# Attention and mixture-of-experts kernel on eight cores: inputs laid out in contiguous DRAM pieces, and tile 1's products with the context accumulated in one set of PSUM columns

## The chip, the cores and the metric

The kernel runs on the 8 cores of one Trainium2 chip. Every core computes 256 of the 2048 tokens and gets its own copy of all weights and of the whole context, so the cores exchange nothing. The metric is the device time in microseconds of the slowest core. PE is TensorE (PEld its weight loads), DVE is VectorE, ACT is ScalarE, POOL is GpSimd, and SP is SyncE, which here does nothing but issue loads and stores.

## The reference

One gated cross-attention block, then two rounds of a mixture of six experts with two shared experts. What matters here is the attention:

```python
x = x + tanh(g_xattn) * attention(layernorm(x), ctx)     # x: 2048 x 256, ctx: 1601 x 192

q = xn @ Wq + bq;  k = ctx @ Wk + bk;  v = ctx @ Wv + bv
attn = softmax(q @ k.T / sqrt(32))                        # one softmax over 1601 keys
out  = attn @ v @ Wo + bo
...
x = x + tanh(g_ffn) * experts(layernorm(x))               # two rounds, experts of 256 x 256 matrices
```

All inputs are float32, and the kernel keeps nearly that precision by writing each operand as a high part (rounded to float32r) and a low part (what the rounding left), and by multiplying high with high, low with high and high with low.

## The kernel before, in words

A core's 256 tokens are two tiles of 128 (t = 0, 1). The values are never formed: the probabilities are multiplied with the context itself (1601 rows of 192, padded to 13 blocks of 128 rows), and a product of Wv and Wo, made on the chip by `value_weights`, is applied afterwards. The order of all work is written out by hand, one program for each engine.

**Loads.** SP issues them one behind another (L356 to L383): tile 0 of x, two of the four attention matrices, four blocks of the transposed context (`y_raw`), three parts of the context's rows (`yn_raw`), the other two attention matrices, then 22 expert and shared matrices (`w_raw`, L382) of 128 x 512 in the order of `SPLIT_ORDER`. ACT's queue loads tile 1 of x and the small constants (`small_in`, L505). In DRAM, `w_att`, `w_ffn`, `ctxT` and `ctx` each have 128 rows, one for each partition, and a load takes a piece out of every row: 2 KB out of 8 KB (`w_att`), 2 KB out of 44 KB (`w_ffn`), 3.1 KB out of 12.5 KB (`ctxT`), and 2.3 to 4.5 KB out of 9.75 KB (`ctx`).

**Start.** DVE and POOL normalise x, PE transposes it (L1008), ACT copies half of the turned tile (L510), and PE makes q (L1019) and the folded keys (L1029). ACT's copy stands in its queue behind two tiny operations on `small_in` (L507, L508), which wait for that load.

**Scores and probabilities.** 40 products of 400 columns make the scores (L1062), ACT takes the exponent (L542), PE transposes the probabilities in blocks of 128 x 128 (L1087), ACT casts the blocks to their high part `pT_hi` (L548), and DVE subtracts to get the low part `pT_lo` (L728). Between these, ACT casts the first two matrices of the experts (`sets_high(0, 2)`, L502), which wait for their loads and stand ahead of tile 1's casts in ACT's queue.

**The products with the context** (`value_product`, L1089 to L1107, four groups of 2, 4, 3 and 4 blocks for each tile). The tensor `yn` holds each block's high rows and low rows side by side. One product with `pT_hi` as the stationary operand passes over both, 384 columns (L1100): columns 0 to 191 collect high with high, columns 192 to 383 high with low. One product with `pT_lo` over the high rows, 192 columns (L1104), adds into columns 0 to 191. Each product loads its own stationary operand.

**The scaling** (`values`, L742 to L753). DVE scales columns 192 to 383 by the softmax's sum and the gate into `u_low` (L749), waits for that, then scales columns 0 to 191 and adds `u_low` (L752). The result u is turned by PE (`value_transposes`, L1114), cast by ACT (L552) and by DVE (`values_low`, L757), and multiplied with the folded output matrix (`attention_out`, six products at L979).

**Around tile 1's end** PE runs: tile 1's products with the context, `attention_out(0)`, `value_transposes(1)`, the input added (L1121), `attention_out(1)`, 14 products on constant data that keep the array busy (L999), and the turned tiles of the next stage (L1140). DVE runs there: `gate_scale(1)`, `values(1)`, `residual(0)` (L763) and `statistics(0)` (L768), which wait for `attention_out(0)`, `values_low(1)`, and then the rest of the normalisation.

Of the kernel before, what the change touches and what calls it, by code (L numbers as in the profile page):

```python
# [16 lines left out]
F32 = mybir.dt.float32  # L17
# [130 lines left out]
def build(nc, x, ctxT, ctx, w_att, b_o, w_ffn, small, b_down, norm_rows, out):  # L148
    with ExitStack() as stack:
# [54 lines left out]
        u_low = at("u_low", [P, TILES, D], F32, place[0])  # L204
# [148 lines left out]
        def _(sp):  # L353
# [3 lines left out]
            def attention_weights(n):  # L357
                sp.dma_start(wa[:, ATT_PARTS[n]], w_att[:, ATT_PARTS[n]]).then_inc(ld_wa[n], 16)

            def context_block(b):  # L360
                lo, hi = SB[b]
                sp.dma_start(y_raw[:, 2 * lo:2 * hi], ctxT[:, 2 * lo:2 * hi]).then_inc(ld_y[b], 16)
# [7 lines left out]
            for h in range(len(YN_PART)):  # L370
                sp.dma_start(yn_part(yn_raw[:, :, LO, :], h), yn_part(ctx, h)).then_inc(ld_yn[h], 16)
# [4 lines left out]
            for n, (s, m) in enumerate(SPLIT_ORDER):  # L376
                if n == BD_BEHIND:
                    sp.dma_start(bd_raw[:], b_down).then_inc(ld_bd, 16)
                if n == FIRST_LATE:
                    sp.wait_ge(s_mm, TILES * len(SB))  # L380
                first = (sum(WMATS[:s]) + m) * MAT
                sp.dma_start(w_raw[s][:, mat(m)], w_ffn[:, first:first + MAT]).then_inc(ld_w[s][m], 16)  # L382
# [280 lines left out]
        def _(dve):  # L663
# [79 lines left out]
            def values(t):  # L743

                dve.wait_ge(u_mm, t + 1)
                dve.wait_ge(gate_done, t + 1)
                if t == 0:
                    dve.wait_ge(u_const, 1)
                nc.vector.tensor_scalar(u_low[:, t, 0:DC], ps[:, U_BANK[t], DC:2 * DC], scale_out[:, t:t + 1], None,  # L749
                                        ALU.mult).then_inc(u_part, 1)  # L750
                dve.wait_ge(u_part, t + 1)
                nc.vector.scalar_tensor_tensor(out=u32[:, t, 0:DC], in0=ps[:, U_BANK[t], 0:DC], scalar=scale_out[:, t:t + 1],  # L752
                                               in1=u_low[:, t, 0:DC], op0=ALU.mult, op1=ALU.add).then_inc(u_dve, 1)  # L753
# [221 lines left out]
        def _(pe):  # L975
# [114 lines left out]
            def value_product(t, i):  # L1090
# [8 lines left out]
                for kb in TGRP[i]:  # L1099
                    nc.tensor.matmul(ps[:, U_BANK[t], 0:2 * DC], pT_hi[t][:, kb * P:kb * P + P],  # L1100
                                     yn[:, kb, :, :].rearrange("p h d -> p (h d)"), start=(kb == 0), stop=False)
# [234 lines left out]
```

## Time and profile before

| what | us |
|---|---|
| three timed runs | 117.98, 127.80, 130.28 (median 127.80) |
| the profiled execution | 117.93 |
| span of its slowest core (core 2) | 116.0 |
| spans of its eight cores | 114.6 to 116.0 |
| what lies around the span (117.93 - 116.0) | 1.9 |

A span runs from a core's first to its last instruction. The page prints core 1 (span 115.7); the answers of the trace used below are of core 2 unless they name another. A piece of the chain of waits shows what released the next step, with its start and its length in microseconds. A row of a timeline has the start, the length, the engine, the line, the operation, what is written and read, the shape, the count, and in brackets the idle time before it with what ended it. The length of a group of products includes the time in which the last one drains out of the array, so the rate of products is read from one start to the next or from the chain.

### The profile page before, as it was taken

How to read it: one execution, taken by the hardware profiler on the slowest of the kernel's cores; microseconds unless marked ns; L12 is line 12 of the kernel's file. 1: busy time of each engine (PE TensorE's matmuls, PEld its weight loads, DVE VectorE, ACT ScalarE, POOL GpSimd, SP SyncE). 2: the span in 40 equal slices, each digit the busy share in tenths (PEclk: the TensorE clock that was granted, in tenths of full speed). 3: DMA queues.
4: the chain of work that ended last, by engine and by line, in shares of the span. 5: the costliest groups of instructions: out<-in, count | busy, mean ns of one | idle time of the engine just before them, and what ended most of it. 6: DMA issues, size and time to landing. Idle time of an engine off the chain costs nothing.

```text
span 115.7 us, 2348 instructions; the slowest of 8 cores (114.6 to 116.0 us)
## 1 busy us (share of the span) xinstructions
PE 109.0 (94%) x811; PEld 105.4 (91%) x811; DVE 84.1 (73%) x211; ACT 70.2 (61%) x160; POOL 47.0 (41%) x60
## 2 busy tenths in 40 slices
PE   5999999999999999999999999999999999999940
PEld 5978999899988899999999999969999999999930
DVE  0626997836757549859997898654987799578892
ACT  4117967887478967897369665323567764555530
POOL 7650049849077999955484227210000000000230
PEclk9999998888899999999999999999999999999998
DMA  2899999999998300000000000000000000000002
GB/s 87 198 267 312 312 244 260 342 326 261 288 303 308 117 0 0 0 0 6 3 0 0 6 0 0 0 0 6 3 0 0 0 6 0 3 0 0 0 0 91
DMA packets 7053, 10.84 MB, mean 94 GB/s; under 512 B 769, under 2 KB 3074, under 8 KB 7042
## 3 DMA queue, kind: packets, MB, share of 16 engines
q1 hardware_dynamic: 6754, 10.52, 30.7%
q10 hardware_dynamic: 288, 0.17, 0.5%
q8 instruction: 6, 0.10, 0.4%
q14 instruction: 5, 0.04, 0.1%
HBM read 10.43 MB, written 0.26 MB: 92 GB/s over the span
## 4 chain that ended last, share of the span: by engine, by line
PE 85%; DVE 4%; DMA 2%; ACT 2%; issue 2%; POOL 1%; POOLq 1%; DVEq 0%; ACTq 0%
PE ps L979 54%; PE ps L1062 7%; PE ps L1100 5%; PE ps L999 4%; PE ps L1087 3%; PE ps L1104 3%; DMA x_in<-x 2%; PE ps L1040 2%; PE ps L1029 2%; PE ps L1019 2%; PE ps L1140 1%; DVE acc L924 1%; DVE bn L668 1%; ACT xT_hi L585 1%; ACT a_hi L616 1%
## 5 line engine op out<-in xcount | busy, mean ns | idle before, releaser
L454 POOL TENSOR_TENSOR w_lo<-w_raw,w_hi 128x512 fp32r<-128x512 f32 x22 | 28.5, 1320 | 14.4 <-ACT w_hi L502 10.0
L824 DVE SCALAR_TENSOR_TENSOR h_lo<-ps,small_in,h_hi 128x256 fp32r<-128x256 f32 x32 | 14.0, 479 | 10.4 <-ACT h_hi L597 10.3
L597 ACT ACTIVATE h_hi<-ps,small_in 128x256 fp32r<-128x256 f32 x32 | 13.5, 476 | 7.4 <-PE ps L979 7.3
L979 PE MATMUL ps<-xT_hi,w_hi 128*128 128x256 f32 x64 | 17.0, 288 | 0.3 <-ACT xT_hi L585 0.2
L605 ACT ACTIVATE sg<-ps,small_in 128x256 f32<-128x256 f32 x32 | 13.5, 475 | 5.8 <-PE ps L979 5.7
L979 PE MATMUL ps<-h_hi,w_hi 128*128 128x256 f32 x64 | 16.7, 284 | 0.0
L979 PE MATMUL ps<-xT_hi,w_lo 128*128 128x256 f32 x64 | 16.7, 282 | 0.0
L979 PE MATMUL ps<-h_hi,w_lo 128*128 128x256 f32 x64 | 16.5, 280 | 0.0
L480 POOL TENSOR_TENSOR a_lo<-aa,a_hi 128x256 fp32r<-128x256 f32 x2 | 1.5, 744 | 33.4 <-ACT a_hi L616 33.4
L979 PE MATMUL ps<-w_hi,a_hi 128*128 128x256 f32 x56 | 14.5, 280 | 0.0
L979 PE MATMUL ps<-w_lo,a_hi 128*128 128x256 f32 x56 | 14.4, 280 | 0.0
L836 DVE SCALAR_TENSOR_TENSOR aa<-ps,small_in,sg 128x256 f32<-128x256 f32 x28 | 12.2, 478 | 1.6 <-ACT sg L605 1.5
L979 PE MATMUL ps<-xT_lo,w_hi 128*128 128x256 f32 x64 | 12.9, 283 | 0.0
L502 ACT CAST w_hi<-w_raw 128x512 fp32r<-128x512 f32 x22 | 12.8, 623 | 0.0
L979 PE MATMUL ps<-h_lo,w_hi 128*128 128x256 f32 x64 | 12.7, 279 | 0.0
L979 PEld LDWEIGHTS ps<-xT_hi,w_hi 128*128 128x128 f32 x64 | 12.2, 190 | 0.5 <-ACT xT_hi L585 0.5
L622 ACT CAST a_hi<-aa 128x512 fp32r<-128x512 f32 x12 | 7.5, 623 | 8.1 <-DVE aa L836 7.6
L979 PEld LDWEIGHTS ps<-xT_hi,w_lo 128*128 128x128 f32 x64 | 12.2, 190 | 0.0
L979 PEld LDWEIGHTS ps<-h_hi,w_lo 128*128 128x128 f32 x64 | 12.1, 189 | 0.0
L979 PEld LDWEIGHTS ps<-h_hi,w_hi 128*128 128x128 f32 x64 | 12.1, 189 | 0.0
L999 PE MATMUL ps<-warm_rows 128*128 128x256 f32 x63 | 10.9, 334 | 1.2 <-DVE warm_rows L664 1.2
L979 PE MATMUL ps<-w_hi,a_lo 128*128 128x256 f32 x56 | 11.2, 281 | 0.0
(144 smaller groups left out, 241.6 us busy)
## 6 DMA issues: line engine op xcount, KB each, us to landing
w_raw<-w_ffn SPq DMA_DIRECT2D x22, 256.0 KB, 10.3
y_raw<-ctxT SPq DMA_DIRECT2D x3, 400.0 KB, 7.7
wa<-w_att SPq DMA_DIRECT2D x4, 256.0 KB, 8.2
yn_raw<-ctx SPq DMA_DIRECT2D x1, 576.0 KB, 9.9
y_raw<-ctxT SPq DMA_DIRECT2D x1, 402.0 KB, 9.1
yn_raw<-ctx SPq DMA_DIRECT2D x1, 384.0 KB, 10.7
yn_raw<-ctx SPq DMA_DIRECT2D x1, 288.0 KB, 10.1
w_rows<-norm_rows SPq DMA_DIRECT2D x1, 256.0 KB, 11.0
```

What stands on the lines that cost most here:

```text
L454: nc.gpsimd.tensor_tensor(w_lo[s][:, mat(m)], w_raw[s][:, mat(m)], f(w_hi[s][:, mat(m)]), ALU.subtract).then_inc(w_split_lo[s], 1)
L502: nc.scalar.copy(w_hi[s][:, mat(m)], w_raw[s][:, mat(m)]).then_inc(w_split_hi[s], 1)
L597: nc.scalar.activation(h_hi[:, n % 2, c, :], ps[:, H_BANKS[n % 3], c * TOK:c * TOK + TOK], ACT.Identity, bias=colp[:, BU + C * k + c:BU + ...
L605: nc.scalar.activation(sg[:, n % 2, c, :], ps[:, G_BANKS[n % 2], c * TOK:c * TOK + TOK], ACT.Silu, bias=colp[:, BG + C * k + c:BG + C * k ...
L622: nc.scalar.copy(a_hi[:, m % 3], aa[:, m % 2]).then_inc(a_act, C)
L824: nc.vector.scalar_tensor_tensor(out=h_lo[:, n % 2, c, :], in0=ps[:, H_BANKS[n % 3], c * TOK:c * TOK + TOK], scalar=colp[:, BU + C * k + c ...
L836: nc.vector.scalar_tensor_tensor(out=dst, in0=ps[:, H_BANKS[n % 3], c * TOK:c * TOK + TOK], scalar=colp[:, BU + C * k + c:BU + C * k + c + 1],
L979: last = nc.tensor.matmul(dst, left, right, start=(start and i == 0), stop=(stop and i == len(pairs) - 1))
L999: nc.tensor.matmul(ps[:, bank, 0:WARM], warm_rows[:, 0:P], warm_rows[:], start=True, stop=True)
L1062: m = nc.tensor.matmul(ps[:, SCORE[t][b], 0:hi - lo], zt[:, left, t * P:t * P + P], yk[:, right, lo:hi], start=(n == 0), stop=(n == EE))
L1087: m = nc.tensor.transpose(ps[:, SCORE[t][i], n * P:n * P + P], prob[t][:, kb * P:kb * P + P], ident[:])
L1100: nc.tensor.matmul(ps[:, U_BANK[t], 0:2 * DC], pT_hi[t][:, kb * P:kb * P + P], yn[:, kb, :, :].rearrange("p h d -> p (h d)"), start=(kb == ...
```

## The change

Four arrays are packed anew on the host, so that the bytes of one load lie side by side in DRAM; the number of loads, their order, their sizes and their places in SBUF stay. In `value_product`, tile 1's 13 products of 384 columns become 26 of 192 columns: for each block one over the high rows and one over the low rows with the same stationary operand, both into columns 0 to 191, which then hold the whole sum. In `values`, tile 1's two steps on DVE become one scaling. Tile 0 stays as it was.

```diff
-        u_low = at("u_low", [P, TILES, D], F32, place[0])
+        u_low = at("u_low", [P, D], F32, place[0])
...
-                sp.dma_start(wa[:, ATT_PARTS[n]], w_att[:, ATT_PARTS[n]]).then_inc(ld_wa[n], 16)
+                sp.dma_start(wa[:, ATT_PARTS[n]], w_att[n * P:n * P + P, :]).then_inc(ld_wa[n], 16)
...
-                sp.dma_start(y_raw[:, 2 * lo:2 * hi], ctxT[:, 2 * lo:2 * hi]).then_inc(ld_y[b], 16)
+                block = ctxT[2 * lo * P:2 * hi * P].rearrange("(p n) -> p n", p=P)
+                sp.dma_start(y_raw[:, 2 * lo:2 * hi], block).then_inc(ld_y[b], 16)
...
-                sp.dma_start(yn_part(yn_raw[:, :, LO, :], h), yn_part(ctx, h)).then_inc(ld_yn[h], 16)
+                lo, hi = YN_PART[h][0] * P * DC, (YN_PART[h][-1] + 1) * P * DC
+                part = ctx[lo:hi].rearrange("(p k d) -> p k d", p=P, d=DC)
+                sp.dma_start(yn_part(yn_raw[:, :, LO, :], h), part).then_inc(ld_yn[h], 16)
...
-                first = (sum(WMATS[:s]) + m) * MAT
-                sp.dma_start(w_raw[s][:, mat(m)], w_ffn[:, first:first + MAT]).then_inc(ld_w[s][m], 16)
+                first = (sum(WMATS[:s]) + m) * P
+                sp.dma_start(w_raw[s][:, mat(m)], w_ffn[first:first + P, :]).then_inc(ld_w[s][m], 16)
...
-                nc.vector.tensor_scalar(u_low[:, t, 0:DC], ps[:, U_BANK[t], DC:2 * DC], scale_out[:, t:t + 1], None,
-                                        ALU.mult).then_inc(u_part, 1)
-                dve.wait_ge(u_part, t + 1)
-                nc.vector.scalar_tensor_tensor(out=u32[:, t, 0:DC], in0=ps[:, U_BANK[t], 0:DC], scalar=scale_out[:, t:t + 1],
-                                               in1=u_low[:, t, 0:DC], op0=ALU.mult, op1=ALU.add).then_inc(u_dve, 1)
+                if t == 0:
+                    nc.vector.tensor_scalar(u_low[:, 0:DC], ps[:, U_BANK[t], DC:2 * DC], scale_out[:, t:t + 1], None,
+                                            ALU.mult).then_inc(u_part, 1)
+                    dve.wait_ge(u_part, 1)
+                    nc.vector.scalar_tensor_tensor(out=u32[:, t, 0:DC], in0=ps[:, U_BANK[t], 0:DC], scalar=scale_out[:, t:t + 1],
+                                                   in1=u_low[:, 0:DC], op0=ALU.mult, op1=ALU.add).then_inc(u_dve, 1)
+                else:
+                    nc.vector.tensor_scalar(u32[:, t, 0:DC], ps[:, U_BANK[t], 0:DC], scale_out[:, t:t + 1], None,
+                                            ALU.mult).then_inc(u_dve, 1)
...
-                    nc.tensor.matmul(ps[:, U_BANK[t], 0:2 * DC], pT_hi[t][:, kb * P:kb * P + P],
-                                     yn[:, kb, :, :].rearrange("p h d -> p (h d)"), start=(kb == 0), stop=False)
+                    if t == 0:
+                        nc.tensor.matmul(ps[:, U_BANK[t], 0:2 * DC], pT_hi[t][:, kb * P:kb * P + P],
+                                         yn[:, kb, :, :].rearrange("p h d -> p (h d)"), start=(kb == 0), stop=False)
+                    else:
+                        for half_ in (HI, LO):
+                            nc.tensor.matmul(ps[:, U_BANK[t], 0:DC], pT_hi[t][:, kb * P:kb * P + P], yn[:, kb, half_, :],
+                                             start=(kb == 0 and half_ == HI), stop=False)
```

The host side joins the pieces in the matching order (`np.concatenate` over flattened blocks instead of along the columns).

On PE, tile 1's products with the context behind `value_weights` (L1040), before the change; `pT_hi_127` and `pT_lo_129` are tile 1's probabilities, and a product of plain float32 counts once here and twice in the trace:

```order
L1040 MATMUL ps<-wa 128x256 x4
L1100 MATMUL ps<-yn,pT_hi_127 128x384 x2
L1104 MATMUL ps<-yn,pT_lo_129 128x192 x2
L1100 MATMUL ps<-yn,pT_hi_127 128x384 x4
L1104 MATMUL ps<-yn,pT_lo_129 128x192 x4
L1100 MATMUL ps<-yn,pT_hi_127 128x384 x3
L1104 MATMUL ps<-yn,pT_lo_129 128x192 x3
```

The same place on PE after the change, where every line number is a few higher:

```order
L1047 MATMUL ps<-wa 128x256 x4
L1112 MATMUL ps<-yn,pT_hi_127 128x192 x4
L1116 MATMUL ps<-yn,pT_lo_129 128x192 x2
L1112 MATMUL ps<-yn,pT_hi_127 128x192 x8
L1116 MATMUL ps<-yn,pT_lo_129 128x192 x4
L1112 MATMUL ps<-yn,pT_hi_127 128x192 x6
L1116 MATMUL ps<-yn,pT_lo_129 128x192 x3
```

Each product of 384 columns has become two of 192, in the same place between the same neighbours; nothing else moved on PE.

On DVE, the end of tile 1's attention before the change, from the gate's scale to the statistics of tile 0 (`u_92` is u, `bn_69` the statistics):

```order
L741 TENSOR_SCALAR scale_out<-rinv,tanh_g 128x1
L749 TENSOR_SCALAR u_low<-ps,scale_out 128x192
L752 SCALAR_TENSOR_TENSOR u_92<-ps,scale_out,u_low 128x192
L763 TENSOR_TENSOR ps<-ps,x_in 128x256
L768 BN_STATS bn_69<-ps 128x6
L757 TENSOR_TENSOR uT_lo<-ps,uT_hi 128x256
```

And after it:

```order
L744 TENSOR_SCALAR scale_out<-rinv,tanh_g 128x1
L759 TENSOR_SCALAR u_92<-ps,scale_out 128x192
L770 TENSOR_TENSOR ps<-ps,x_in 128x256
L775 BN_STATS bn_69<-ps 128x6
L764 TENSOR_TENSOR uT_lo<-ps,uT_hi 128x256
```

One step is gone between the scale and u; the steps behind it keep their order.

## Rows read from the trace of the kernel before

**Rows 1.** The page, the chain that ended last: share of the span by engine.

```profile
PE 85%; DVE 4%; DMA 2%; ACT 2%; issue 2%; POOL 1%; POOLq 1%; DVEq 0%; ACTq 0%
```

**Rows 2.** Spans of two of the eight cores.

```profile
core 0: 115.9 us, clock 0.968
core 2: 116.0 us, clock 0.964
```

**Rows 3.** The chain of waits, 26 to 35 us: start, length, what.

```profile
26.10 1.71 PE ps L1087 x13
...
30.79 0.79 PE ps L1100 x4
31.58 0.42 PE ps L1104 x4
...
32.86 0.73 PE ps L1100 x4
33.59 0.44 PE ps L1104 x4
34.02 0.03 issue
34.05 0.43 DVE u_low L749
...
34.50 0.43 DVE u L752
34.93 0.04 issue
34.97 0.44 PE ps L1114 x2
```

**Rows 4.** Timeline of PE, 34 to 37 us.

```profile
34.34 0.40 PE L979 MATMUL ps<-wvo_hi,uT_lo 128*128 128x256 f32 x2
34.97 0.44 PE L1114 MATMUL ps<-ident,u 128*128 128x128 f32 x2 [0.23 <-DVE u L752]
...
36.45 0.40 PE L979 MATMUL ps<-wvo_hi,uT_lo 128*128 128x256 f32 x2
```

**Rows 5.** Timeline of DVE, 34 to 36 us.

```profile
34.84 0.42 DVE L763 TENSOR_TENSOR ps<-ps,x_in 128x256 f32<-128x256 f32 x1
...
35.85 0.42 DVE L757 TENSOR_TENSOR uT_lo<-ps,uT_hi 128x256 fp32r<-128x256 f32 x1
```

**Rows 6.** Windows of core 4: busy time and count by engine, PEclk, DMA.

```profile
48.00:52.00 4.00, 4.00 (x36) 4.00 (x35) 2.44 (x6) 4.00 (x10) 2.60 (x3) 1.00 0.02 4
52.00:56.00 4.00, 4.00 (x32) 4.00 (x32) 3.90 (x9) 1.47 (x5) 1.67 (x2) 0.84 0.01 2
```

**Rows 7.** Windows of core 2, the same columns.

```profile
28.00:30.00 2.00, 2.00 (x10) 1.68 (x9) 0.66 (x2) 1.24 (x3) 0.30 (x1) 0.81 0.91 236
...
32.00:34.00 2.00, 2.00 (x17) 2.00 (x16) 1.00 (x4) 1.97 (x5) 1.28 (x1) 1.00 1.00 304
```

**Rows 8.** Timeline of SP and of ACT: the first expert matrices.

```profile
12.40 4.04 SPq L382 DMA_DIRECT2D w_raw<-w_ffn  x4
...
24.82 1.15 ACT L502 CAST w_hi<-w_raw 128x512 fp32r<-128x512 f32 x2
```

**Rows 9.** DMA issues by line, KB each, median us to landing.

```profile
w_raw<-w_ffn SPq DMA_DIRECT2D x22, 256.0 KB, 10.0
```

**Rows 10.** Timelines of ACT and PE at the start, core 2.

```profile
7.12 0.20 ACT L507 ACTIVATE bqs<-small_in 128x1 f32<-128x1 f32 x1 [4.19 <-DMA small_in<-small]
```

```profile
6.44 0.63 PE L1008 MATMUL ps<-ident,ln_xn 128*128 128x128 f32 x4 [1.04 <-DVE ln_xn L687]
...
7.82 1.97 PE L1019 MATMUL ps<-xn_t,wa 128*128 128x256 f32 x8 [0.17 <-ACT xn_t L510]
```

**Rows 11.** Timeline of PE at the start, core 1.

```profile
6.34 0.63 PE L1008 MATMUL ps<-ident,ln_xn 128*128 128x128 f32 x4 [0.25 <-DVE ln_xn L687]
...
7.42 1.97 PE L1019 MATMUL ps<-xn_t,wa 128*128 128x256 f32 x8
```

More of the change, by code:

```diff
@@ L1294 @@
     ctxT = np.stack([yT[:P], np.concatenate([yT[P:], yT[P:]])], axis=1)
-    ctxT = np.concatenate([ctxT[:, :, lo:hi].reshape(P, -1) for lo, hi in SB], axis=1)
+    ctxT = np.concatenate([ctxT[:, :, lo:hi].reshape(-1) for lo, hi in SB])
     ctx = np.zeros((KB * P, DC), y.dtype)
@@ L1298 @@
     ctx = ctx.reshape(KB, P, DC).transpose(1, 0, 2)
+    ctx = np.concatenate([ctx[:, part[0]:part[-1] + 1].reshape(-1) for part in YN_PART])
     wk, bk = a["L0_xattn_Wk"].T, a["L0_xattn_bk"]
@@ L1305 @@
     w_att = np.concatenate([rows_by_partition(w) for w in (
-        a["L0_xattn_Wq"], keys, wv, a["L0_xattn_Wo"])], axis=1)
+        a["L0_xattn_Wq"], keys, wv, a["L0_xattn_Wo"])])
     experts = [[a["L0_ffn_exp_Wup"][e], a["L0_ffn_exp_Wg"][e], a["L0_ffn_exp_Wdown"][e]] for e in range(NE)]
@@ L1309 @@
     ws = sum([experts[0], shared] + experts[1:], [])
-    w_ffn = np.concatenate([rows_by_partition(m) for m in ws], axis=1)
+    w_ffn = np.concatenate([rows_by_partition(m) for m in ws])
     sbg = a["L0_ffn_share_bg"]
@@ L1324 @@
                 "b_down": b_down, "norm_rows": a["L0_ffn_norm_w"].reshape(1, -1)}
-    assert w_att.shape == (P, WA) and small.shape == (P, NSMALL)
+    assert w_att.shape == (len(ATT_PARTS) * P, C * D) and small.shape == (P, NSMALL)
     repeated = {k: np.ascontiguousarray(v) for k, v in repeated.items()}
```

## The prediction, as it was put on record

> **What bounds the kernel now.** I read the chain of waits first, since it says which engine sets the end. On the page PE holds 85% of it [rows 1]: a step on another engine matters only where PE stands idle for it. The spans say whose trace to read: core 2 is the slowest with 116.0, core 0 follows with 115.9 [rows 2], so that what core 2 alone loses is worth 0.1 us at most. The chain between 26 and 35 us then shows the place of the second edit [rows 3]: PE runs tile 1's products with the context until 34.02, two steps of DVE follow at 34.05 and 34.50, and at 34.97 PE turns their result. The timelines of PE and DVE say what stands beside that: PE works on `attention_out(0)`, whose last two products start at 34.34, and is idle for 0.23 us before the turn [rows 4]; DVE goes on with tile 0 at 34.84 and takes the low half of the turned tile at 35.85 [rows 5]. Last come the places where a load could be waited for [rows 8 to 11].
>
> The profiled execution took 117.93, its span 116.0 and 1.9 around it. All sums are made against it. It agrees with the lowest of the three timed runs (117.98), while their median is 127.8; the forecast is for an execution like the profiled one. A measurement of this kernel tells about 2%, 2.4 us, from no change.
>
> **The split products, on PE.** Removed are 13 products of 384 columns, added 26 of 192 with the same stationary operand twice. Two groups of four stand in the chain: 0.79 and 0.73 us for the wide ones, 0.42 and 0.44 for the narrow ones with `pT_lo` [rows 3], so 0.19 and 0.1075 each. 26 x 0.1075 = 2.80 against 13 x 0.19 = 2.47: 0.33 us more. Two narrow products cost 0.215 where one wide one cost 0.19, and the rows hint why: the granted clock was 0.81 of full at 28 to 30 us and 1.00 at 32 to 34 [rows 7], and the wide products went from 0.1975 to 0.1825 with it while the narrow ones stayed (0.105, 0.11). Columns don't set the pace of a narrow product.
>
> The Trainium skill names what does: on its page "TensorE: Matmul & The Clock Gate", section "LDWEIGHTS (loading the stationary operand)", a load takes the operand's columns divided by 1.2 in ns, which is 107 ns for 128 columns; the 0.1075 agrees. The section "Back-to-back issue gap" of the same page has columns over 2.4 plus 2.5 ns for a single product, 82.5 ns for 192 and 162.5 for 384; by that formula the split would cost an estimated 0.03 us instead of 0.33. The narrow rows speak for the first rule.
>
> No row shows two products in succession with one stationary operand of this kind, so I bound the price from both sides. By columns alone, 36 products of 256 columns in 4 us at full clock [rows 6] are 0.111 each, 0.083 for 192, and 26 of them 2.17: 0.30 less than before. By the 128 x 128 turns, 1.71 us for 13 [rows 3], 0.1315 each and 3.42 in all: 0.95 more. I take 0.1075, from the row of the same width, place and destination; those products add into columns that the one before has just written, as the new ones will, so this addition to the same columns is already in the price.
>
> **The step saved, on DVE.** From 34.50 to 34.97 stands one step with its hand-over [rows 3]. The new path is one step: the last product ends 0.33 later at 34.35, then 0.03 + 0.43 + 0.04, so u is there at 34.85. But PE must be free too. The last two products of `attention_out(0)` start at 34.34 and occupy the array for 2 x 0.111, until 34.56 [rows 4, 6]; 0.33 later that is 34.89. So PE's queue releases the turn at 34.89 in place of DVE at 34.97: a gain of 0.08 us. The idle 0.23 us is gone, and of DVE's 0.47 nearly all pays for the split. With the bounds: at 0.30 less PE is free at 34.26 and u is there at 34.22, so the turn comes 0.71 earlier; at 0.95 more PE is free at 35.51, 0.54 later.
>
> What is late next: `attention_out(0)` also releases tile 0's path on DVE. Its end moves from 34.74 to 35.07, and `residual(0)` starts at about 35.10 in place of 34.84 [rows 4, 5]. A dependent step on DVE follows after 0.45 (34.05 to 34.50), an independent one after 0.34 (34.50 to 34.84), so the low half of the turned tile starts at about 35.10 + 0.45 + 0.34 = 35.89 in place of 35.85 and ends at 36.31. The products that need it would start at 36.45 - 0.08 = 36.37 [rows 4]. That is hidden by 0.06 us; without the cover it costs 0.1 at most.
>
> **The contiguous pieces.** Number, order, sizes and SBUF places of the loads stay; only where each of the 128 pieces is read from changes. No row shows these loads with the new addresses. Faster loads find nothing to release on PE: the first expert matrices are issued from 12.40 and land after 10.0, at 22.4, and ACT takes them at 24.82 because of its place in the queue [rows 8, 9]. The one load that the slowest core waits for is `small_in`: on core 2 ACT's copy came late behind it, and from the start of PE's turns to the q products 1.38 us passed, on core 1 1.08 [rows 10, 11]. So 0.30 us could be won on core 2, of which core 0 leaves 0.1. `small_in` itself is not changed and only shares the DMA engines. From the other side, loads slower by 2.4 us at 22.4, 11%, would use up the cover of the expert matrices, and `small_in` has no cover at all: each microsecond there costs one. I take 0, since that side of the trace stands on waits for order and not for bytes, with ends of -0.1 and +1.0.
>
> **The sum.** -0.08 for the two edits of tile 1 and 0 for the loads: 117.93 - 0.08 = 117.85, so 117.9.
>
> **The rivals.**
> *Two halves cost what the whole did.* If the second product of a pair finds its operand loaded, a narrow product costs half a wide one, 0.095, and the split nothing. Then PE is free at 34.56 and u is there at 34.52, the turn comes 0.41 earlier, and the time is 117.5. For it: the pairs do share their operand. Against it: the narrow rows don't follow the clock, and PEld counts one load for each product (17 and 16 in one window [rows 7]). The page's formula for the gap (the Trainium skill, as above) would give an estimated 0.38 earlier.
>
> *The loads come later (slower than before).* Place: the first 7 us, where `small_in`'s short rows share the DMA engines with SP's pieces. If those are served in denser trains, `small_in` lands later. It decides from a landing at about 6.8 us on (PE's turns end at 7.07, and two small operations stand between); core 2 is beyond that already with 7.12 [rows 10]. One microsecond later is +1.0: 118.9. For it: core 2's wait of 4.19 us there. Against: no piece gets larger or more numerous.
>
> *The clock.* At 0.84 core 4 made 32 products in 4 us, at 1.00 36 [rows 6], so such a window costs 0.44 us. If the other rate of products in tile 1 makes core 2's low stretch [rows 7] one or two such windows longer or shorter, the time is 117.1 to 117.5 or 118.4 to 118.8. For it: cores of one execution differ in it. Against: PE's work changes in 4 of 116 us only.
>
> *The layout does nothing and the split is not hidden at all* is the forecast with its cover gone, 0.1 above, and stands inside its band.
>
> **How the numbers follow.** The forecast, 117.9 with its own range of 117.5 to 118.3, gets 0.64; halves that cost what the whole did 0.12; later loads 0.09; the clock 0.12, half to each side; 0.03 remains. From 116.9 to 119.2 holds all of these but the tails of the loads and of the clock, and leaves out somewhat under 2 in 10. Beyond 2% (below 115.6 or above 120.3) none of the cases reaches by its own price; it would take `small_in` 2.4 us later or a low clock over five such windows. I give 0.04 to faster, 0.06 to slower, 0.90 to within 2%.
>
> **What would show it right or wrong.** In the profile of the changed kernel tile 1's 26 products should take 0.105 to 0.11 us each in the chain, the one step on DVE should start 0.03 behind the last of the narrow products, and PE should turn u without idle time before it, with PE and not DVE as the releaser. `residual(0)` should follow `attention_out(0)` about 0.3 later than before. A pair at 0.19 would speak for the first rival, a pair near 0.26 for the upper bound. The loads should show the same counts and sizes, and no wait of ACT for `w_raw`. A wait for `small_in` beyond 5 us on the slowest core would speak for the second rival. The prediction is wrong if the time leaves 116.9 to 119.2, and its reasons are wrong if DVE still releases the turn.

## The result, and the profile after

The kernel after took 128.19 us in the median of 4 runs (127.98 to 128.52), the kernel before 122.89 in the median of its 4 (116.48, 117.98, 127.80, 130.28). The ratio is 1.096, with a 95% interval of 1.065 to 1.126: slower. The forecast of 117.9, with a range of 116.9 to 119.2, missed.

The first view to read is the span and the mean granted clock of each core, here in the profiled execution of the kernel after (127.98 us).

```profile
core 0: 126.2 us, clock 0.830
core 1: 125.8 us, clock 0.827
core 2: 115.0 us, clock 1.000
core 3: 114.8 us, clock 0.992
core 4: 114.7 us, clock 0.992
core 5: 113.9 us, clock 0.989
core 6: 114.2 us, clock 0.998
core 7: 114.6 us, clock 0.994
```

Against [rows 2] six cores are faster than the slowest ones of before were, and two neighbours are 11 us slower. Windows of these two kinds of core show when they part (busy time and count of PE, PEld, DVE, ACT, POOL; PEclk; DMA share; GB/s). First core 0:

```profile
10.00:12.00 2.00, 2.00 (x11) 1.69 (x10) 1.76 (x5) 1.06 (x3) 0.00 (x0) 1.00 0.90 290
12.00:14.00 2.00, 2.00 (x12) 2.00 (x11) 1.91 (x5) 1.97 (x6) 0.00 (x0) 0.82 1.04 322
...
60.00:64.00 4.00, 4.00 (x32) 4.00 (x31) 4.00 (x9) 2.88 (x7) 2.98 (x2) 0.81 0.00 0
```

And core 2 in the same stretches:

```profile
10.00:12.00 2.00, 2.00 (x11) 1.82 (x11) 1.76 (x4) 1.19 (x4) 0.00 (x0) 1.00 0.94 285
12.00:14.00 2.00, 2.00 (x13) 2.00 (x12) 1.91 (x5) 2.00 (x5) 0.00 (x0) 1.00 1.05 300
...
60.00:64.00 4.00, 4.00 (x36) 4.00 (x36) 3.33 (x9) 2.84 (x7) 1.35 (x1) 1.00 0.02 4
```

On both cores the same work runs up to 12 us. Then core 0 falls to a granted clock of 0.81 and keeps it until its end; at 60 to 64 us it makes 32 products where core 2 makes 36. In the profiled execution of before all eight cores fell to 0.81 as well, and later (14.9 to 16.2 us, though their scores had started at 10.9 to 11.7), and they came back: cores 4 to 7 at 22.6 to 23.0 us, with a second dip from 53 to 57, and cores 0 to 3 at 31.0 to 31.4 ([rows 6, 7] show a piece of each). Here this pair does not come back, and the slowest core is the metric. In what follows a *pair* is cores 0-1, 2-3, 4-5 or 6-7, and a pair is called *low* when its mean clock lies below 0.9. In every execution both cores of a pair were low or both were not. Of the 20 pairs in the five executions of after that came with a clock for each core 7 were low, and each execution had one at least. The ratio above therefore sets executions of after that have a low pair against those of before that, by their times, have none (116.48 and 117.98); where both kinds occur in one kernel, the text below counts them. With two of four against none of four executions of that kind, the size of the ratio is in part the luck of the draw; the experiments show how much.

The place of the second edit, on core 2, whose clock is 1.00 throughout; the chain of waits, to be held against [rows 3]:

```profile
29.37 0.89 PE ps L1112 x8
30.27 0.45 PE ps L1116 x4
...
33.06 0.73 PE ps L986 x6
33.79 0.22 PE ps L1126 x2
34.01 0.43 PE ps L1133 x2
34.45 0.03 issue
34.47 1.14 PE ps L986 x6
35.61 1.67 PE ps L1006 x14
```

DVE has left the chain: the turn (L1126) follows PE's own products without the 0.23 us of [rows 4]. A narrow product takes 0.89 / 8 = 0.111 us. On core 0, at 0.81, the same eight take 1.07, 0.134 each.

The start of the program, core 2, ACT and then PE, against [rows 10]:

```profile
4.49 0.20 ACT L510 ACTIVATE bqs<-small_in 128x1 f32<-128x1 f32 x1 [1.54 <-DMA small_in<-small]
...
6.83 0.37 ACT L513 COPY xn_t<-ps 128x256 f32<-128x256 f32 x1 [2.05 <-PE ps L1015]
```

```profile
6.28 0.63 PE L1015 MATMUL ps<-ident,ln_xn 128*128 128x128 f32 x4
...
7.35 1.97 PE L1026 MATMUL ps<-xn_t,wa 128*128 128x256 f32 x8
...
11.19 7.65 PE L1069 MATMUL ps<-yk,zt 128*128 128x400 f32 x40
```

`small_in` is there 2.6 us earlier than in [rows 10], and ACT's copy then waits for PE and not for the load. Core 2 gains most: over the eight cores the operation behind `small_in` starts at 4.39 to 6.25 us, in before at 4.89 to 7.12. The median landing of the expert matrices is 10.9 us on this core, where [rows 9] have 10.0 (9.0 to 11.0 over the eight cores, before 9.6 to 10.3); no core waits for them.

### The profile page after: what moved, and what is told of

Same layout as the page of the kernel before. It is cut to its first block, busy times and chain, and to the rows that moved or that the text cites. A ratio compares the mean times of both kernels' runs of the same rounds, so it can differ in the third digit from the quotient of the medians.

```text
span 126.2 us, 2373 instructions; the slowest of 8 cores (113.9 to 126.2 us)
## 1 busy us (share of the span) xinstructions
PE 119.8 (95%) x824; PEld 116.8 (93%) x824; DVE 84.3 (67%) x210; ACT 70.6 (56%) x160; POOL 47.1 (37%) x60
## 4 chain that ended last, share of the span: by engine, by line
PE 93%; DVE 2%; ACT 1%; issue 1%; POOL 1%; POOLq 0%; ACTq 0%
PE ps L986 61%; PE ps L1006 7%; PE ps L1069 6%; PE ps L1094 3%; PE ps L1112 3%; PE ps L1116 3%; PE ps L1108 2%; PE ps L1047 2%; PE ps L1036 1%; PE ps L1026 1%; PE ps L1152 1%; DVE acc L931 1%; ACT sq L631 1%; PE ps L1258 1%; ACT xT_hi L588 1%
## 5 line engine op out<-in xcount | busy, mean ns | idle before, releaser
L831 DVE SCALAR_TENSOR_TENSOR h_lo<-ps,small_in,h_hi 128x256 fp32r<-128x256 f32 x32 | 14.0, 479 | 14.2 <-ACT h_hi L600 14.1
L600 ACT ACTIVATE h_hi<-ps,small_in 128x256 fp32r<-128x256 f32 x32 | 13.4, 472 | 10.7 <-PE ps L986 10.6
L986 PE MATMUL ps<-xT_hi,w_hi 128*128 128x256 f32 x64 | 18.7, 310 | 0.4 <-ACT xT_hi L588 0.4
L608 ACT ACTIVATE sg<-ps,small_in 128x256 f32<-128x256 f32 x32 | 13.4, 472 | 9.9 <-PE ps L986 9.9
L986 PE MATMUL ps<-h_hi,w_hi 128*128 128x256 f32 x64 | 18.4, 306 | 0.0
L986 PE MATMUL ps<-xT_hi,w_lo 128*128 128x256 f32 x64 | 18.3, 304 | 0.0
L986 PE MATMUL ps<-h_hi,w_lo 128*128 128x256 f32 x64 | 18.2, 303 | 0.0
L843 DVE SCALAR_TENSOR_TENSOR aa<-ps,small_in,sg 128x256 f32<-128x256 f32 x28 | 12.2, 478 | 4.1 <-ACT sg L608 4.1
L986 PEld LDWEIGHTS ps<-xT_hi,w_hi 128*128 128x128 f32 x64 | 14.0, 219 | 0.6 <-ACT xT_hi L588 0.6
L986 PEld LDWEIGHTS ps<-xT_hi,w_lo 128*128 128x128 f32 x64 | 14.1, 220 | 0.0
L986 PEld LDWEIGHTS ps<-h_hi,w_lo 128*128 128x128 f32 x64 | 14.0, 219 | 0.0
L986 PEld LDWEIGHTS ps<-h_hi,w_hi 128*128 128x128 f32 x64 | 14.0, 219 | 0.0
L1006 PE MATMUL ps<-warm_rows 128*128 128x256 f32 x63 | 11.6, 349 | 1.2 <-DVE warm_rows L667 1.2
L505 ACT CAST w_hi<-w_raw 128x512 fp32r<-128x512 f32 x22 | 12.7, 621 | 0.0
L986 PEld LDWEIGHTS ps<-w_lo,a_hi 128*128 128x128 f32 x56 | 12.3, 220 | 0.0
L986 PEld LDWEIGHTS ps<-w_hi,a_hi 128*128 128x128 f32 x56 | 12.3, 220 | 0.0
## 6 DMA issues: line engine op xcount, KB each, us to landing
yn_raw<-ctx SPq DMA_DIRECT2D x1, 288.0 KB, 11.1
w_rows<-norm_rows SPq DMA_DIRECT2D x1, 256.0 KB, 11.6
```

Source lines behind the costliest of these rows:

```text
L505: nc.scalar.copy(w_hi[s][:, mat(m)], w_raw[s][:, mat(m)]).then_inc(w_split_hi[s], 1)
L600: nc.scalar.activation(h_hi[:, n % 2, c, :], ps[:, H_BANKS[n % 3], c * TOK:c * TOK + TOK], ACT.Identity, bias=colp[:, BU + C * k + c:BU + ...
L608: nc.scalar.activation(sg[:, n % 2, c, :], ps[:, G_BANKS[n % 2], c * TOK:c * TOK + TOK], ACT.Silu, bias=colp[:, BG + C * k + c:BG + C * k ...
L831: nc.vector.scalar_tensor_tensor(out=h_lo[:, n % 2, c, :], in0=ps[:, H_BANKS[n % 3], c * TOK:c * TOK + TOK], scalar=colp[:, BU + C * k + c ...
L843: nc.vector.scalar_tensor_tensor(out=dst, in0=ps[:, H_BANKS[n % 3], c * TOK:c * TOK + TOK], scalar=colp[:, BU + C * k + c:BU + C * k + c + 1],
L986: last = nc.tensor.matmul(dst, left, right, start=(start and i == 0), stop=(stop and i == len(pairs) - 1))
```

## The experiments

The runs fall into five groups (a *call* in the recorded expectations), each on a chip of its own; the kernel before ran beside in each. Since a low pair costs 11 us and decides an execution, the counts are the measurement. "Scores start" is the range over the eight cores of the profiled execution (the first product of 400 columns).

| group | kernel | scores start, us | low pairs | executions without a low pair | median, us | without a low pair, us |
|---|---|---|---|---|---|---|
| 1 | before | | 25 of 68 | 0 of 17 | 128.03 | |
| 1 | e4 (before) | 11.7 to 15.2 | 7 of 24 | 1 of 6 | 127.53 | 120.5 |
| 1 | e2 (split) | 11.0 to 15.5 | 5 of 24 | 2 of 6 | 128.30 | 120.0, 120.3 |
| 1 | e1 (layout) | 11.0 to 11.6 | 33 of 48 | 0 of 12 | 127.91 | |
| 1 | e3 (after) | 11.1 to 11.6 | 23 of 32 | 0 of 8 | 128.50 | |
| 2 | before | | 11 of 72 | 10 of 18 | 120.77 | 117.5 to 120.9 |
| 2 | e5 | 11.0 to 11.7 | 9 of 48 | 3 of 12 | 127.52 | 116.9 to 118.1 |
| 2 | e6 | 11.4 to 15.6 | 0 of 20 | 5 of 5 | 120.31 | 120.0 to 120.8 |
| 2 | e7 | 15.4 to 16.1 | 0 of 20 | 5 of 5 | 120.73 | 120.6 to 121.2 |
| 2 | e8 | 12.8 to 14.1 | 0 of 32 | 8 of 8 | 118.73 | 118.5 to 119.1 |
| 3 | before | | 10 of 44 | 4 of 11 | 127.66 | 119.6 to 121.9 |
| 3 | e9 (after) | 11.1 to 11.9 | 9 of 32 | 1 of 8 | 128.11 | 117.4 |
| 3 | e10 | 11.0 to 13.4 | 8 of 28 | 1 of 7 | 128.01 | 118.2 |
| 3 | e11 | 12.3 to 12.8 | 2 of 24 | 5 of 6 | 117.69 | 117.5 to 117.8 |
| 3 | e12 | 11.1 to 11.7 | 9 of 32 | 2 of 8 | 133.13 | 123.9, 124.8 |
| 4 | before | | 10 of 108 | 19 of 27 | 120.17 | 116.8 to 121.8 |
| 4 | e13 | 12.2 to 12.9 | 3 of 44 | 9 of 11 | 117.47 | 117.2 to 118.4 |
| 4 | e14 | 12.2 to 12.9 | 0 of 44 | 11 of 11 | 117.67 | 117.5 to 119.5 |
| 4 | e15 | 12.2 to 12.9 | 0 of 20 | 5 of 5 | 119.12 | 117.3 to 122.0 |
| 4 | e16 | 12.4 to 12.7 | 0 of 44 | 11 of 11 | 117.91 | 117.6 to 119.5 |
| 5 | before | | 12 of 44 | 3 of 11 | 127.59 | 117.4 to 121.2 |
| 5 | e17 | 11.6 to 12.7 | 2 of 28 | 5 of 7 | 117.50 | 117.1 to 117.5 |
| 5 | e18 (after) | 11.1 to 11.7 | 13 of 24 | 0 of 6 | 128.36 | |

**Group 1: which half of the change.** The two halves apart, and both kernels again. e1 is the kernel after with `values`, `value_product` and `u_low` of before; e2 is the kernel before with those three of after.

```diff
 e1_layout: the change's lines on DRAM pieces only
 e2_split:  the change's lines on value_product, values and u_low only
```

> The contiguous pieces alone; tile 1's products and its two steps of VectorE stand as in the kernel before. Theory A (the contiguous pieces bring cores to a granted clock of 0.83 for a whole execution): as the changed kernel, every execution near 128 us with at least one pair of neighbouring cores near 126 us at 0.83 and the other cores near 114.5 at 0.99. Theory B (the split of tile 1's products brings it): as the kernel before, executions from 116.5 to 118 us among those near 128 to 130. Theory C (the low clock falls on executions by chance and neither edit matters): about half of the executions near 117, for this kernel and for all others. On a core at full clock the layout alone should leave the span at 114.5 to 115.5.

> Tile 1's split products and its single step of VectorE alone; the loads as in the kernel before. Theory A: as the kernel before, executions of 116.5 to 118 us among slower ones. Theory B: every execution near 128 us with a pair of cores at 0.83. Theory C: about half of the executions near 117. On a core at full clock tile 1's 26 narrow products should take 0.111 us each, 2.88 us in all, and the turn of tile 1's result should follow attention_out(0) with no idle time of TensorE, so that the stretch from tile 1's first product to the next stage's first product is 0.2 us longer than before (9.72 us there).

> The changed kernel once more, as the yardstick on this chip. Theories A and B: every execution near 128 us, with a pair of cores at 0.83. Theory C: about half of the executions near 117 us, the five seen so far having been bad luck (1 in 30).

> The kernel before once more, as the other yardstick. All theories: some executions at 116.5 to 118 us and some near 128 to 130. What is open is which cores are slow in its slow executions, and whether they are at 0.83 for the whole execution, as in the changed kernel.

The layout alone has 33 of 48 pairs low, the split alone 5 of 24, before 25 of 68: the layout raises the count (2.75 low pairs an execution against 1.47, and no execution of before has more than two), the split does not. Theory C, for which neither edit mattered, expected about half of the executions near 117 in every kernel; e1, e3 and before have none of 37. The ratios mislead here: e1 to before is 1.000 (0.996 to 1.004) and e2 to before 0.938 (0.933 to 0.943), because on this chip every execution of before in the comparison has a low pair, and one costs as much as four. Against e1, e3 adds the split alone: 128.50 against 127.91, so at a granted clock of 0.83 the split costs some 0.6 us.

e4's profile shows what the old layout does instead. Core 0, ACT, then PE, then a window:

```profile
8.96 0.20 ACT L507 ACTIVATE bqs<-small_in 128x1 f32<-128x1 f32 x1 [6.02 <-DMA small_in<-small]
```

```profile
9.66 3.29 PE L1019 MATMUL ps<-xn_t,wa 128*128 128x256 f32 x8 [1.88 <-ACT xn_t L510]
...
15.01 2.17 PE L1062 MATMUL ps<-yk,zt 128*128 128x400 f32 x10
```

```profile
10.00:12.00 2.00, 2.00 (x7) 1.60 (x6) 0.00 (x0) 0.65 (x2) 0.26 (x3) 0.53 1.00 310
```

`small_in` comes 4.5 us later than on core 2 of after, PE stands idle for 1.88 us, its clock falls to the level of 1.2 GHz, and the scores start at 15.0. The profile shown ahead of the prediction is of an execution in which this did not happen (its scores started at 10.9 to 11.7 on all cores). Core 0 moved 50 GB/s from 3 to 6 us in e4 and 174 in after. In before late starts seem common: cores of pairs that are not low take 113.6 to 120.7 us in groups 1 to 5, in e1 113.7 to 115.1.

**Group 2: which loads, and what PE does ahead of the scores.**

```diff
 e5_w_att_only:    of the change, only the lines on w_att
 e6_all_but_w_att: of the change, the lines on ctxT, ctx and w_ffn
 e7_before_no_pause (on before):
-            keep_warm(WARM_TURN, SCORE[0][3])
+            keep_warm(WARM_TURN + 20, SCORE[0][3])
-            keep_warm(WARM_GAP, SCORE[0][3])
+            keep_warm(WARM_GAP + 20, SCORE[0][3])
 e8_after_no_early_warm (on after):
-            keep_warm(WARM_START, SCORE[0][3])
-            keep_warm(WARM_TURN, SCORE[0][3])
-            keep_warm(WARM_GAP, SCORE[0][3])
```

> Of the new layout only the attention weights (w_att) lie as contiguous pieces; context, context rows, FFN weights and the products are as before. Theory E (early weights bring the low clock): the weights that PE waits for first land sooner, so neighbouring cores go from the first products into the scores without a pause and together, and a pair of cores falls to a granted clock of 0.81 as often as with the whole layout (33 of 48 pairs there): 0.6 to 0.8 of the pairs low, nearly every execution at 127 to 129 us. Theory F (the contiguous reading of the bulk, context and FFN weights, brings it): the odds of the kernel before, 0.3 to 0.4 of the pairs low. Theory C (neither; the states of a chip drift): the same odds in all kernels of this call, whatever they are.

> The complement: context, context rows and FFN weights as contiguous pieces, the attention weights in long rows as before, products as before. Theory E: 0.3 to 0.4 of the pairs low, one execution in five or so with no low pair at 116 to 120 us. Theory F: 0.6 to 0.8 of the pairs low. Theory C: as the other kernels of this call.

> The kernel before, with its layout, but 20 more warm products of PE (256 columns each, 2.1 us at the full clock) behind the transposes and 20 more ahead of the products with the keys' weights: PE does not pause while it waits for the first loads. Undisturbed cores should take 114 to 120 us, up to 3 us more where the loads were early. Theory E in its first form (it is the missing pause of PE ahead of the scores that lets a pair fall): 0.6 to 0.8 of the pairs low though the layout is the old one. Theory E in its second form (it is that neighbouring cores begin the scores at the same moment): in between, as the extra products even the starts out only in part. Theories F and C: 0.3 to 0.4.

> The kernel after, without the 30 warm products of PE at the start (22 ahead of the transposes, 5 and 3 behind): PE comes idle to the first products and runs its first microseconds at the clock of an idle engine. This costs an undisturbed core 2 to 4 us (some of the scores' first 3 us at half clock): 116 to 119 us. Theory E, first form: pauses ahead of the scores keep a pair from falling to 0.81: fewer than 0.3 of the pairs low and most executions under 121 us, below both kernels' medians. Second form, and theory F: the odds of the new layout stay (0.6 to 0.8), the time 128 to 131 us. Theory C: as the other kernels of this call.

The attention weights are the part that makes the start alike on all cores (e5: scores from 11.0 to 11.7; e6: from 11.4 to 15.6, with PE idle for up to 2.6 us behind ACT's `xn_t`; from 3 to 6 us the cores of e6 moved 50 to 214 GB/s, those of e5 180 to 225). Low pairs: 9 of 48 against 0 of 20. But before has 11 of 72 on this chip, which e5 does not exceed by pairs (by executions it does, 9 of 12 with a low pair against 8 of 18), so the group says which array makes the start alike and only hints that this raises the count. Both forms of theory E fell with e7: PE ran on without a pause behind the transposes, the cores started within 0.7 us of each other, and no pair was low, where e5 beside it had a low pair in 9 of 12 executions. What e7 and e8 have in common is a later start of the scores.

**Group 3: the moment, the unbroken stretch, or the loads.**

```diff
 e10_start_warm_only (on after):
-            keep_warm(WARM_TURN, SCORE[0][3])
-            keep_warm(WARM_GAP, SCORE[0][3])
 e11_gap_plus_10 (on after):
-            keep_warm(WARM_GAP, SCORE[0][3])
+            keep_warm(WARM_GAP + 10, SCORE[0][3])
 e12_loads_held (on after):
             context_block(3)
+            sp.wait_ge(s_mm, 1)
             for h in range(len(YN_PART)):
```

> The kernel after, unchanged, as the measure for the other three on this chip: chips and calls differ in how often a pair of cores runs at 0.81 (the kernel before: 25 of 68 pairs on one chip, 11 of 72 on another). All theories: as often as before on this chip or more often; 0.4 to 0.8 of the pairs low, most executions at 127 to 129 us.

> The kernel after without the 5 and 3 warm products behind the transposes and behind the queries (the 22 at the start stay): the scores begin up to 0.8 us earlier, behind two short pauses. Theory D (it is the early moment of the scores that makes a pair fall; later starts escape, as with more warm products and with none): as many low pairs as the kernel after or more, 127 to 129 us. Theory W (it is PE's unbroken stretch of products from the first warm one into the scores): fewer than half as many low pairs, and undisturbed executions at 116 to 117 us. Theory C (states drift, the kernel does not matter): as the kernel after.

> The kernel after with 13 in place of 3 warm products ahead of the products with the keys' weights: the scores begin 1.1 us later and PE has no pause more than before. Theory D: fewer than half as many low pairs as the kernel after, an undisturbed execution at 117.5 to 118.5 us. Theory W: as many low pairs as the kernel after or more, 128 to 130 us. Theory M (the loads): as the kernel after, or a little fewer.

> The kernel after with every load of SP behind the context blocks (context rows, the second half of the attention weights, the FFN weights) held until the first block of scores is done, about 14 us: the DMA engines fall quiet when the scores begin, and what comes later is late by some 5 to 10 us, so that undisturbed cores take 118 to 126 us. Theory M (the loads beside the first scores, in DRAM traffic or current, make a pair fall): almost no pair low. Theories D and W: as many low pairs as the kernel after, and those cores another 10 to 12 us longer than the free ones. Theory C: as the kernel after.

e11, 1.1 us later, has 2 of 24 pairs low where after has 9 of 32, and 117.69 us in the median. e10 did not start the scores earlier as meant (PE then waits 0.44 us for `xn_t`), so it does not test an earlier moment; that its pauses in place of the eight products change nothing (8 of 28) speaks against theory W. e12 settles the loads. Core 4's windows there:

```profile
12.00:13.00 1.00, 1.00 (x8) 1.00 (x7) 0.93 (x3) 1.00 (x3) 0.00 (x0) 1.00 0.00 0
13.00:14.00 1.00, 1.00 (x7) 1.00 (x6) 0.97 (x2) 1.00 (x4) 0.00 (x0) 0.99 0.00 0
14.00:15.00 1.00, 1.00 (x7) 1.00 (x6) 1.00 (x4) 0.50 (x2) 0.00 (x0) 0.81 0.00 0
```

The clock falls at 14 us while the core's DMA engines have moved nothing for two microseconds (from 13 to 14 us no core moved anything), and 9 of 32 pairs are low, as many as in e9: theory M is out. The four cores that fell in this profile did so at 13.1 to 14.0 us, later than the 11.9 to 13.0 of the profiles with the loads on time.

**Group 4: does it hold, is it the warm products, and the price of the split.** e13, e14 and e15 have the edit of e11 on the layout alone, on after and on before. e16 puts a pause in place of the ten products:

```diff
 e16_after_pause (on after):
+            pool.wait_ge(q_mm, C)
+            nc.gpsimd.memset(idle[:], 0.0).then_inc(idled, 1)
...
+            pe.wait_ge(idled, 1)
             pe.wait_ge(ld_wa[1], 16)
```

> The layout alone (products of tile 1 as in the kernel before), with 13 in place of 3 warm products ahead of the keys' products. Theory D (a scores' start 1.1 us later rarely lets a pair fall to 0.81): most executions with no low pair, at 117.3 to 117.8 us. Beside e14 it gives the price of the split in executions with no low pair: 0 to 0.3 us less than e14 by the trace, 0.1 more by the prediction.

> The kernel after with 13 in place of 3 warm products ahead of the keys' products, again, on whatever chip this call gets. Theory D: most executions with no low pair, 117.4 to 117.9 us, as before on another chip (5 of 6). Theory C (the last call was chance): low pairs as often as the kernel after, three executions in four at 128 us or more.

> The kernel before with 13 in place of 3 warm products ahead of the keys' products. Cores whose first loads come early start the scores 1.1 us later, the others where they started. Theory D: fewer low pairs than the kernel before in this call, and what is left in most executions is the late loads: 118.5 to 121 us, 1 to 3 us above e13. Theory C: as the kernel before.

> The kernel after, with a pause in place of ten warm products: PE waits, ahead of the keys' products, for a fill of 1536 columns on GpSimd that begins when the queries' products are done; the scores begin about 1 us later and PE stands idle for as long. Theory D: as few low pairs as e14, and 117.4 to 118 us. Theory W2 (the warm products themselves, light work of ones ahead of the scores, keep a pair from falling): as many low pairs as the kernel after, 128 us.

None of 44 pairs is low in e14 and none of 44 in e16, whose PE stands idle instead of running warm products:

```profile
10.86 1.99 PE L1041 MATMUL ps<-q,wa 128*128 128x256 f32 x8 [1.14 <-POOL idle L443]
12.50 1.80 PE L1074 MATMUL ps<-yk,zt 128*128 128x400 f32 x8
```

The kernel after did not run on this chip, and low pairs are rare on it: 10 of 108 in before, in 8 of 27 executions. So the weight of W2's test lies also on e8, which has none of the 30 early warm products and no low pair in 8 executions, where e5 beside it has one in 9 of 12. Both delay the scores without warm products: it is the delay, then, and not what PE does in it (W2 is out). e15 has no low pair either, in only 5 executions; its times of 117.3 to 122.0 fit what the old layout costs by itself, the late loads, but its profile (117.3) is of an execution without them.

e13 and e14 differ in the split alone, and both run here at a granted clock of 1.00. PE in e13 (core 3), then in e14 (core 4):

```profile
28.86 0.69 PE L1103 MATMUL ps<-yn,pT_hi 128*128 128x384 f32 x2
...
29.59 0.88 PE L1103 MATMUL ps<-yn,pT_hi 128*128 128x384 f32 x4
30.31 0.58 PE L1107 MATMUL ps<-yn,pT_lo 128*128 128x192 f32 x4
...
32.76 0.30 PE L982 MATMUL ps<-wvo_hi,uT_hi 128*128 128x256 f32 x1
...
33.88 0.44 PE L1117 MATMUL ps<-ident,u 128*128 128x128 f32 x2 [0.23 <-DVE u L755]
...
34.78 0.39 PE L982 MATMUL ps<-wvo_hi,uT_hi 128*128 128x256 f32 x1
...
35.60 1.84 PE L1002 MATMUL ps<-warm_rows 128*128 128x256 f32 x14
```

```profile
29.04 0.77 PE L1112 MATMUL ps<-yn,pT_hi 128*128 128x192 f32 x4
...
29.87 1.05 PE L1112 MATMUL ps<-yn,pT_hi 128*128 128x192 f32 x8
30.77 0.61 PE L1116 MATMUL ps<-yn,pT_lo 128*128 128x192 f32 x4
...
33.56 0.31 PE L986 MATMUL ps<-wvo_hi,uT_hi 128*128 128x256 f32 x1
...
34.29 0.38 PE L1126 MATMUL ps<-ident,u 128*128 128x128 f32 x2
...
35.13 0.39 PE L986 MATMUL ps<-wvo_hi,uT_hi 128*128 128x256 f32 x1
...
35.77 0.50 PE L986 MATMUL ps<-wvo_hi,uT_lo 128*128 128x256 f32 x2
36.11 1.84 PE L1006 MATMUL ps<-warm_rows 128*128 128x256 f32 x14
```

Counted from tile 1's first product, and within 0.02 us the same on all eight cores of both: `attention_out(0)` starts at 3.90 and 4.52 (+0.62), the turn at 5.02 and 5.25 (+0.23), `attention_out(1)` at 5.92 and 6.09 (+0.17), the warm products behind it at 6.74 and 7.07 (+0.33). The medians of the executions without a low pair agree, 117.41 and 117.67, and so do the spans of the cores of pairs that are not low, 115.1 and 115.5 in the median. The split costs 0.3 us at full clock.

**Group 5: from where the delay counts.**

```diff
 e17_start_plus_10 (on after):
-            keep_warm(WARM_START, SCORE[0][3])
+            keep_warm(WARM_START + 10, SCORE[0][3])
```

> The kernel after with 32 in place of 22 warm products at the start, ahead of the transposes: everything behind it (queries, keys' products, scores, and the splits of the context that ScalarE and VectorE do between them) moves together by 0.5 to 1.1 us, and the distance from the queries' products to the scores stays as in the kernel after. Theory D in its plain form (what counts is how late the scores start from the beginning of the program): few low pairs, 117 to 118 us. Theory Q (what counts is the stretch from the queries' products to the scores, which e11, e14 and e16 make 1.1 us longer): as many low pairs as the kernel after in this call (e18), most executions at 128 to 129 us.

> The kernel after, unchanged, on the chip of this call, as the measure for e17: low pairs as often as the kernel before in this call or more often, undisturbed cores at 114.4 to 115 us against 113.7 to 119 in the kernel before.

Ten warm products ahead of everything do the same as ten between queries and keys: 2 of 28 pairs low against 13 of 24, 117.50 us against 128.36, with the scores 0.7 us later in the mean of the eight cores. Theory Q is out; of the theories tried, what is left is how late the scores start from the beginning of the program.

Taken together, versions whose scores start 0.7 to 1.2 us later (e11, e13 to e17) have 7 of 204 pairs low; 152 of the 204 come from group 4, so the strict comparisons are e11 with e9 (1 of 6 executions with a low pair against 7 of 8) and e17 with e18 (2 of 7 against 6 of 6). The kernel after has 45 of 88 in groups 1, 3 and 5, before (with e4) 54 of 180 in the same groups. By executions the two lie closer: 1 of 22 of after and 8 of 45 of before are without a low pair, and in the median of a group after is only 0.4 to 0.8 us slower there. Pairs of one execution need not be independent, so the counts by execution are the safer ones. Before holds its own cross-check, which rests on spans and not on a change made for it: I call a pair of before early if its slower core ends by 115.5 us, or by 127.0 if it is low (the pair's price added). Of the early ones 67 of 219 were low in all five groups (with e4), of the late ones 8 of 141; in group 4, 10 of 69 and none of 39. And early pairs of before are low about as often as those of after in the same group: 28 of 50 and 21 of 29 in group 1, 8 of 27 and 8 of 29 in group 3, 11 of 27 and 12 of 22 in group 5. So the layout does not make an early core more prone; it leaves no late ones.

## Why the prediction was wrong, step by step

- **"The forecast is for an execution like the profiled one."** This choice failed first. Two of the three runs shown lay at 127.8 and above, and the text set them aside with one sentence. The profile of a 117.93 execution does not show what a 127.8 one does; but it had all eight cores at 0.81 for 8 or 15 us, and what a clock that stays there costs was not asked.
- **The contiguous pieces, taken as 0 "since that side of the trace stands on waits for order and not for bytes".** This step failed. The first loads do matter: with the new layout `small_in` and the first attention weights come early on every core, so that the scores start at 10.9 to 11.9 on every core of the profiles of after. By itself that gains: e5 without a low pair reaches 116.9 where before had 117.5 to 120.9 in the same group. But it takes away the late starts, and pairs that start late were seldom low (8 of 141). That the term had this second side is in no row of the prediction.
- **The rival "The clock".** This step failed by the most: it is the term that takes the time out of the range. It had the right quantity in the wrong size and cause: one or two windows of 0.44 us, from the rate of products in tile 1. The same row, kept up for 100 us, is 25 windows and 11 us. Measured, the low clock lasts from 12 us to the end and costs core 0 of after 126.2 - 115.0 = 11.2 us against core 2, and its count follows the start of the scores and not tile 1's products (e2: 5 of 24). The Trainium skill, "TensorE: Matmul & The Clock Gate", Part 1, "Seeing it yourself", has a peak-current limiter that takes a whole die to 13/16 of the clock and holds it while the load lasts. The 0.81 of the traces agrees. The whole die agrees with the profile of before, where cores 0 to 3 came back together and cores 4 to 7 together, and not with that of after, where cores 0 and 1 fell and 2 and 3 ran at 0.99 to 1.00; the holding agrees with after and not with before, whose cores came back under the same products.
- **The split products, +0.33 us.** Mis-sized: +0.62. Four wide products took 0.72 at full clock (0.18 each; my 0.19 was a mean over both clocks), eight narrow ones 0.90 (0.1125; I took 0.1075). That the narrow ones do not follow the clock was wrong: 0.111 at 1.00, 0.134 at 0.81. The rows had been misread there, since core 2's clock rose at 31.2 us, ahead of both narrow groups of [rows 3] (31.58 and 33.59) and inside the first wide one (30.79):

```profile
31.00:31.20 0.20, 0.20 (x3) 0.20 (x2) 0.20 (x1) 0.20 (x1) 0.00 (x0) 0.81 0.88 317
31.20:31.40 0.20, 0.20 (x3) 0.20 (x2) 0.20 (x2) 0.20 (x1) 0.00 (x0) 0.98 1.21 297
31.40:31.60 0.20, 0.20 (x4) 0.20 (x3) 0.20 (x1) 0.20 (x2) 0.00 (x0) 1.00 0.99 266
```

  The first rival, halves at 0.095, is refuted, and the measured price lies inside the bounds of -0.30 and +0.95.
- **The step saved on DVE, turn 0.08 earlier.** Releaser and idle time came as written (PE, and none), and 0.62 - 0.23 = 0.39 us of the split was paid back, where the forecast's own figures give 0.33 + 0.08 = 0.41. With the larger price of the products the turn is 0.23 later and not 0.08 earlier.
- **`residual(0)` late, "hidden by 0.06 us".** It was not hidden. DVE's two rows in e14:

```profile
34.49 0.43 DVE L770 TENSOR_TENSOR ps<-ps,x_in 128x256 f32<-128x256 f32 x1 [0.32 <-PE ps L986]
...
35.31 0.40 DVE L764 TENSOR_TENSOR uT_lo<-ps,uT_hi 128x256 fp32r<-128x256 f32 x1
```

  The low half of the turned tile is done at 35.71, and the products that need it start at 35.77; `attention_out(1)` takes 0.98 instead of 0.82. That is 0.16 us, where the text allowed 0.1 at most.
- **The rival "The loads come later"** is refuted where it was placed: `small_in` came earlier, and the expert matrices, up to 0.9 us slower on core 2, released nothing late.

Summed by these sizes the two edits of tile 1 cost about 0.3 us instead of -0.08, which alone would have stayed inside the range; the other 10 us are the clock. The steps on DVE and on the releaser of the turn came as written, but they bear on tenths of a microsecond.

What stays open: through what a late start of the scores keeps a pair at full clock, and why a microsecond decides. It is not the core's own DMA traffic (e12), not a pause or warm products (e7, e8, e16), not the distance from the queries (e17). Nor is an early start enough to stay low: the profiled execution of before had one on every core and came back. Chips differ as well: before had 10 of 108 pairs low on one and 25 of 68 on another. Starting the scores earlier still was not tried.

## What to carry to other kernels

When runs of a kernel fall into two kinds, ask first which kind the profiled one is, and price the change for both. A faster start can cost more than it gains where it makes it likelier that neighbouring cores fall to a lower clock: here the change plus a delay of about a microsecond (e11, e14, e17) takes 117.5 to 117.7 us in the median, against 128.1 and 128.4 for the change alone (e9, e18) and 120.2 to 127.7 for the kernel before in those groups. Since the split costs 0.3 us, the version to keep is the layout with the delay and without the split (e13, 117.47 in the median); that e13 had 3 of 44 pairs low and e14 none is too little to tell them apart. On a chip like that of group 4, where before has few low pairs, layout and delay gain 2.5 to 2.7 us on before in the median, on those of groups 3 and 5 about 10.

## What the runs showed of the hardware

- The granted clock of 0.81 mostly came by pairs of neighbouring cores: in none of the 924 pairs of executions with a clock for each core was one core below a mean of 0.9 and its neighbour not. In the profiles of after and e1 a pair fell at 11.9 to 13.0 us, in e12 at 13.1 to 14.0, and kept it to the end (11 us of a span of 115). In the profiled execution of before cores 0 to 3 fell within 0.4 us of each other and came back within 0.4 us, 15 us later; cores 4 to 7 did so within 0.5 and 0.4 us, 8 us later.
- Dense products on all eight cores ran for 100 us at 0.99 to 1.00 in nearly all executions of e14 and e16, and at 0.83 on all eight cores in other executions, one of them of after in e18 (spans of 125.9 to 127.2).
- Of products that each load a stationary operand, one of 192 columns took 0.111 to 0.1125 us at full clock and 0.134 at 0.81, one of 384 columns 0.18 at full clock: half the columns saved 0.07 us and not 0.09, and the narrow one followed the clock all the same.
